# The last batch's group norm and channel part: bonus and shift added on TensorE, the gate scaled beforehand, stores on two queues, mixes and end by halves

**Trace summary.** How to read it: one execution, slowest core, us unless ns; L and a number is a source line. 1 busy time by engine, 2 the same in 40 slices (tenths; PEclk the granted TensorE clock), 3 DMA queues, 4 the chain that set the end, 5 groups by cost and what they waited for, 6 DMA issues and landing times.

```text
span 2144.5 us, 28707 instructions
## 1 busy us (share of the span) xinstructions
PE 1916.2 (89%) x11012; PEld 1310.8 (61%) x11012; DVE 1440.3 (67%) x2431; ACT 865.2 (40%) x2023; POOL 501.3 (23%) x242
## 2 busy tenths in 40 slices
PE   6789999999999997888999999999999999985726
PEld 4566666666667664665757666667667576654413
DVE  3366667667667542257878789689778787794852
ACT  3465666666666733222332332432323322322111
POOL 2233334333333311201202212112122122121000
PEclk9789999999999999898999999999999999997868
DMA  7000000000002113455554654645636546334130
GB/s 208 25 1 26 11 35 15 22 26 11 26 11 74 40 64 99 162 187 167 167 178 151 204 168 148 213 150 167 207 128 198 179 145 217 125 115 154 40 98 30
DMA packets 157456, 235.30 MB, mean 110 GB/s; under 512 B 25272, under 2 KB 73144, under 8 KB 157320
## 3 DMA queue, kind: packets, MB, share of 16 engines
q1 hardware_dynamic: 131720, 212.47, 30.2%
q10 hardware_dynamic: 25600, 20.99, 3.1%
HBM read 191.48 MB, written 41.96 MB: 109 GB/s over the span
## 4 chain that ended last, share of the span: by engine, by line
PE 41%; DVE 7%; issue 4%; DMA 2%; ACT 2%; POOL 2%; ACTq 1%; POOLq 0%; SPq 0%; DVEq 0%
PE b_f_bank L1748 9%; PE b_a_bank L1771 8%; PE b_f_bank L1738 7%; PE b_c_bank L1781 7%; DVE b_ring L2016 3%; PE b_c_bank L1771 2%; PE b_y_bank L1831 2%; DVE b_ring L2005 2%; PE b_a_bank L1804 1%; PE b_a_bank L1870 1%; POOL b_mixed L1661 1%; DMA b_o<-b_o_all 1%; PE b_c_bank L1790 1%; DMA b_o_all<-b_osum 1%; DVE b_ring L2023 1%
## 5 line engine op out<-in xcount | busy, mean ns | idle before, releaser
L409 POOL TENSOR_TENSOR a_prob<-a_prob,a_rowinv 128x1024 f32<-128x1024 f32 x128 | 242.2, 1893 | 507.6 <-DVE a_rowinv L864 507.6
L1096 ACT ACTIVATE a_prob<-a_score,a_low 128x256 f32<-128x256 f32 x512 | 253.6, 497 | 228.5 <-DVE a_low L856 228.4
L2016 DVE TENSOR_TENSOR_SCAN b_ring<-b_ws,b_ring 128x1028 f32<-128x1028 f32 x128 | 314.5, 2498 | 3.0
L1771 PE MATMUL b_a_bank<-b_mixed,b_shared 128*128 128x256 f32 x768 | 195.3, 417 | 55.6 <-issue 51.0
L1771 PEld LDWEIGHTS b_a_bank<-b_mixed,b_shared 128*128 128x128 f32 x768 | 161.8, 212 | 85.8 <-issue 58.4
L1738 PE MATMUL b_f_bank<-k_hT_early,k_w_early 128*128 128x256 f32 x896 | 209.9, 389 | 4.1 <-DVE k_enc_early L2069 2.9
L1748 PE MATMUL b_f_bank<-k_w_early 128*128 128x512 f32 x448 | 200.2, 597 | 0.0
L856 DVE CUSTOM_DVE_ANT_0 a_score<-a_score,a_fill 128x256 f32<-128x256 f32 x512 | 196.7, 448 | 4.8 <-DVE a_score L843 0.3
L1738 PEld LDWEIGHTS b_f_bank<-k_hT_early,k_w_early 128*128 128x128 f32 x896 | 169.8, 193 | 43.2 <-issue 21.9
L2005 DVE TENSOR_TENSOR b_ring<-b_ks,b_vs 128x2048 f32<-128x2048 f32 x64 | 182.8, 2856 | 14.9 <-issue 13.7
L1661 POOL TENSOR_TENSOR b_mixed<-b_mixed,b_xaT 128x1024 f32<-128x1024 f32 x40 | 115.0, 2893 | 332.5 <-DVE b_mixed L2033 332.5
(11 more groups left out here) (165 smaller groups left out, 2930.7 us busy)
## 6 DMA issues: line engine op xcount, KB each, us to landing
k_w_early<-in_w_dram SPq DMA_DIRECT2D x64, 1024.0 KB, 5.3
b_vs<-b_v_all SPq DMA_DIRECT2D x32, 512.0 KB, 4.4
b_shared<-in_Wv_dram SPq DMA_DIRECT2D x8, 1024.0 KB, 6.5
b_shared<-in_Wk_dram SPq DMA_DIRECT2D x8, 1024.0 KB, 5.2
b_shared<-in_Wg_dram SPq DMA_DIRECT2D x8, 1024.0 KB, 10.3
b_shared<-in_Wo_dram SPq DMA_DIRECT2D x8, 1024.0 KB, 6.0
b_shared<-in_Wfk_dram SPq DMA_DIRECT2D x8, 1024.0 KB, 5.2
b_shared<-in_Wfv_dram SPq DMA_DIRECT2D x8, 1024.0 KB, 5.3
```

Source lines behind the costliest of these rows:

```text
L409: nc.gpsimd.tensor_tensor(two, two, inv.to_broadcast([P, 2 * TT, SEQ]), ALU.mult)\
L1096: last = nc.scalar.activation(prob[:, slot, a * SEQ:(a + 1) * SEQ], score[:, j, a * SEQ:(a + 1) * SEQ], ACT.Exp, bias=low[:, head, a:a + 1 ...
L1771: last = nc.tensor.matmul(tile(name, k)[:, m * SEQ:(m + 1) * SEQ], w[:, c, (2 * k + m) * P:(2 * k + m + 1) * P], act[:, c, :], start=(c == ...
L2016: last = nc.vector.tensor_tensor_scan(x_, flat(ws[:, :, :]), x_, 0.0, ALU.mult, ALU.add)
```

**Starting point.**

| what | value |
|---|---|
| median of three runs | 2142.84 us (2141.49 to 2145.29) |
| the profiled execution's own time | 2146.19 us |
| its span in the trace | 2144.5 us |
| TensorE busy, share of the span | 89% |
| VectorE busy, share of the span | 67% |
| mean granted TensorE clock | 0.948 of full |

**Task.**

```python
# u: bonus per channel; r, k, v, w, g: projections of mixed rows; s: 16x16 state of each of 32 heads
def step(s, rkvw):
    r_t, k_t, v_t, w_t = rkvw
    a = k_t[..., :, None] * v_t[..., None, :]
    out = jnp.einsum('bhi,bhij->bhj', r_t, u * a + s)
    s = a + w_t[..., :, None] * s
    return (s, out)
_, out = jax.lax.scan(step, s0, rkvw)
og = out.reshape(b, l, h, s_)
m = og.mean(-1, keepdims=True)
va = ((og - m) ** 2).mean(-1, keepdims=True)
og = ((og - m) / jnp.sqrt(va + 1e-05)).reshape(b, l, e) * gn_w + gn_b
x1 = x + og * g @ Wo.T
xc = _ln(x1, ln2_w, ln2_b)
sx2 = jnp.concatenate([state[:, 0:1] - xc[:, :1], xc[:, :-1] - xc[:, 1:]], axis=1)
xk2 = xc + sx2 * ffn_maa_k
xr2 = xc + sx2 * ffn_maa_r
rr = jax.nn.sigmoid(xr2 @ Wfr.T)
kk = jnp.square(jax.nn.relu(xk2 @ Wfk.T))
return x1 + rr * (kk @ Wfv.T)
```

**Modification.** For batch 7 alone (LAST) the part behind the recurrence is done in another way:

- The first four steps' sums are stored as soon as they are copied out; of the second half two tiles are stored from ScalarE's queue and two from SyncE's. The residual xr is loaded ahead of o.
- ScalarE makes z = g/2, and from it sx = z * gn_b and g = z * gn_w, while the steps run.
- TensorE adds dev_head times bv and dev_head times o in one bank, and adds sx times Wo in the banks of the projection; GpSimd does nothing here.
- Squares, Ln and Exp go by halves of 512 columns, and a Ln of a small column stands ahead of them. VectorE makes deviation times g and then times the inverse root, by halves, and each half is projected when it is there.
- Residual and statistics go by halves of rows. The shift is on VectorE, by halves, each followed by the mixes for kk; the mixes for rr come after and have a count of their own.
- VectorE's step 5 stands ahead of batch 6's gating. For batch 7 the gating, the last sum and the store go by halves.

```diff
@@ -1368,6 +1368,12 @@
+        LAST = BATCH - 1
+        def tail_tile(name, k):
+            return BANKS[{"wo": "f", "var": "a"}[name]][k]
         class Round:
@@ -1436,8 +1442,10 @@
-        o_in = Tally(sem("o_in"), 2, 16)
-        c_in = Tally(sem("c_in"), 2, 16)
+        bv_in = Tally(sem("bv_in"), 1, 16)
+        o_in = Tally(sem("o_in"), 1, 16)
+        g_in = Tally(sem("g_in"), 1, 16)
+        xr_in = Tally(sem("xr_in"), 1, 16)
         o_made = Tally(sem("o_made"), 1)
...
@@ -1473,6 +1481,10 @@
                 body(Round(STAGES[i:], STAGES[i - 1:], BATCH - 1 + i))
+        def scan_rows(s):
+            return o_dram[s, :, :].rearrange("(h u j) (e t) -> j e h u t", h=N_HEADS, j=JCOLS, e=2)
@@ -1548,7 +1560,12 @@
                     load_shared("Wk", (d, "kv", 1) if d is not None else (a - 1, "k", 1) if a > 0 else None)
-                if d is not None:
+                if d == LAST:
+                    for k in range(TT):
+                        sp.wait_ge(out_made.sem, out_made.at(d, k + 1))
+                        alone(sp)
+                        sp.dma_start(out_dram[d, k * P:(k + 1) * P, :], xr[:, k, :]).then_inc(out_out.sem, 16)
+                elif d is not None:
                     sp.wait_ge(out_made.sem, out_made.at(d, 1))
@@ -1559,12 +1576,26 @@
                         alone(sp)
-                    sp.dma_start(bv[:, :, :], bv_dram[s, :, :].rearrange("(c p) t -> p c t", p=P)).then_inc(o_in.sem, 16)
-                    sp.dma_start(g[:, :, :], g_dram[s, :, :].rearrange("(c p) t -> p c t", p=P)).then_inc(c_in.sem, 16)
+                    sp.dma_start(bv[:, :, :], bv_dram[s, :, :].rearrange("(c p) t -> p c t", p=P)).then_inc(bv_in.sem, 16)
+                    sp.dma_start(g[:, :, :], g_dram[s, :, :].rearrange("(c p) t -> p c t", p=P)).then_inc(g_in.sem, 16)
                     load_shared("Wo", (a, "k", 1) if a is not None else (d, "kv", 1))
                 if f is not None:
                     next_ff(1)
                     next_ff(2)
+                def load_last():
+                    sp.wait_ge(out_out.sem, out_out.at(s, 0))
+                    alone(sp)
+                    sp.dma_start(xr[:, :, :], x3_dram[s, :, :].rearrange("(a p) n -> p a n", p=P)).then_inc(xr_in.sem, 16)
+                    sp.wait_ge(osum_made.sem, osum_made.at(s, 2))
+                    alone(sp)
+                    for m in range(JMOD // 2, JMOD):
+                        sp.dma_start(scan_rows(s)[m // 2, m % 2, :, STEPS // 2:STEPS, :],
+                                     osum[m * N_HEADS:(m + 1) * N_HEADS, STEPS // 2:STEPS, :]).then_inc(o_out.sem, 16)
+                    sp.wait_ge(o_out.sem, o_out.at(s, 1) + 16 * JMOD)
+                    alone(sp)
+                    sp.dma_start(o[:, :, :], o_dram[s, :, :].rearrange("(c p) t -> p c t", p=P)).then_inc(o_in.sem, 16)
                 if a is not None:
...
@@ -1647,7 +1680,7 @@
             pipeline(sp, body)
-            sp.wait_ge(out_out.sem, out_out.at(BATCH - 1, 1))
+            sp.wait_ge(out_out.sem, out_out.at(LAST, TT))
...
@@ -1834,6 +1868,45 @@
+            def group_norm_last(s):
+                def deviation(src, k, first):
+                    return nc.tensor.matmul(tile("dev", k)[:, :], dev_head[:, :], flat(src[:, 2 * k:2 * k + 2, :]),
+                                            start=first, stop=not first)
+                def output(src, a, cs, first, done):
+                    for c in cs:
+                        last = nc.tensor.matmul(tail_tile("wo", a)[:, :], src[:, c, a * P:(a + 1) * P], wo[:, c, :],
+                                                start=first and c == 0, stop=done and c == CG - 1)
+                    return last
+                pe.wait_ge(bv_in.sem, bv_in.at(s, 1))
+                for k in range(2):
+                    pe.wait_ge(*bank_free(s, "dev", k))
+                    deviation(bv, k, True)
+                wo = loaded("Wo", s)
+                pe.wait_ge(yn_made.sem, yn_made.at(s, 2))
+                pe.wait_ge(*emptied(s, "f2", 7))
+                for a in range(TT):
+                    output(sx, a, range(CG), True, False)
+                pe.wait_ge(o_in.sem, o_in.at(s, 1))
+                for k in range(2):
+                    deviation(o, k, False).then_inc(full_sem("dev"), 1)
+                pe.wait_ge(*emptied(s, "bonus", 1))
+                for k in range(2):
+                    pe.wait_ge(*emptied(s, "dev", k))
+                    for m in range(2):
+                        last = nc.tensor.matmul(tail_tile("var", k)[:, m * SEQ:(m + 1) * SEQ], mean_head[:, :],
+                                                sq[:, 2 * k + m, :], start=True, stop=True)
+                    last.then_inc(full_sem("var"), 1)
+                for k in range(2):
+                    pe.wait_ge(yg_made.sem, yg_made.at(s, k + 1))
+                    for a in range(TT):
+                        last = output(o, a, (2 * k, 2 * k + 1), False, True)
+                        if k == 1:
+                            last.then_inc(full_sem("wo"), 1)
             def first_weights():
@@ -1860,6 +1933,7 @@
                 if d is not None:
+                    pe.wait_ge(xr_made.sem, xr_made.at(d, 2))
                     project(d, "rr", W["Wfr"], g)
@@ -1938,12 +2012,14 @@
                     gate((0,))
-                if s is not None:
+                if s == LAST:
+                    group_norm_last(s)
+                elif s is not None:
                     pe.wait_ge(o_made.sem, o_made.at(s, 1))
                     by_group(s, "dev", lambda cg: dev_head[:, :], lambda cg: o[:, cg, :])
                 if a is not None:
                     gate((0,) if f is not None else (1,))
-                if s is not None:
+                if s is not None and s != LAST:
                     pe.wait_ge(sq_made.sem, sq_made.at(s, 1))
...
@@ -2058,6 +2134,48 @@
+            def finish_last(s):
+                dve.wait_ge(yn_made.sem, yn_made.at(s, 2))
+                for k in range(2):
+                    dve.wait_ge(*emptied(s, "dev", k))
+                    nc.vector.tensor_tensor(flat(o[:, 2 * k:2 * k + 2, :]), tile("dev", k)[:, :],
+                                            flat(g[:, 2 * k:2 * k + 2, :]), ALU.mult).then_inc(y_made.sem, 1)
+                for k in range(2):
+                    dve.wait_ge(y_made.sem, y_made.at(s, k + 1))
+                    dve.wait_ge(rstd_made.sem, rstd_made.at(s, k + 1))
+                    x_ = flat(o[:, 2 * k:2 * k + 2, :])
+                    nc.vector.tensor_tensor(x_, x_, flat(sq[:, 2 * k:2 * k + 2, :]), ALU.mult).then_inc(yg_made.sem, 1)
+                dve.wait_ge(xr_in.sem, xr_in.at(s, 1))
+                for k in range(TT):
+                    dve.wait_ge(*filled(s, "wo", k))
+                    nc.vector.tensor_tensor(xr[:, k, :], tail_tile("wo", k)[:, :], xr[:, k, :], ALU.add)\
+                        .then_inc(empty_sem("wo"), 1)
+                    dve.wait_ge(*emptied(s, "wo", k))
+                    nc.vector.bn_stats(stats[:, 1, k, :], xr[:, k, :]).then_inc(c_links.sem, 1)
+                dve.wait_ge(c_links.sem, c_links.at(s, TT))
+                alone(dve)
+                for k in range(TT):
+                    last = nc.vector.bn_aggr(meanvar[:, 1, k, :], stats[:, 1, k, :])
+                last.then_inc(c_var.sem, 1)
+                ln_apply(s, 1, xr, flat(sq[:, :, :]).rearrange("p (a n) -> p a n", a=TT), c_links, c_std, c_h)
+                for k in range(2):
+                    dve.wait_ge(*emptied(s, "xcT", k))
+                    two = slice(2 * k, 2 * k + 2)
+                    nc.vector.tensor_tensor(sx2[:, two, :], xcT[:, two, 0:SEQ], xcT[:, two, 1:SEQ + 1],
+                                            ALU.subtract).then_inc(sx2_made.sem, 1)
+                    dve.wait_ge(sx2_made.sem, sx2_made.at(s, k + 1))
+                    for cg in (2 * k, 2 * k + 1):
+                        last = nc.vector.scalar_tensor_tensor(out=bv[:, cg, :], in0=sx2[:, cg, :],
+                                                              scalar=col("ffn_maa_k", cg), in1=xcT[:, cg, 1:SEQ + 1],
+                                                              op0=ALU.mult, op1=ALU.add)
+                last.then_inc(xr_made.sem, 1)
+                for cg in range(CG):
+                    last = nc.vector.scalar_tensor_tensor(out=g[:, cg, :], in0=sx2[:, cg, :],
+                                                          scalar=col("ffn_maa_r", cg), in1=xcT[:, cg, 1:SEQ + 1],
+                                                          op0=ALU.mult, op1=ALU.add)
+                last.then_inc(xr_made.sem, 1)
             def take_ff2(f, i):
@@ -2091,6 +2209,8 @@
                     shift_pair(a, (0, 1), 0)
+                if s == LAST:
+                    step(s, 5)
                 if d is not None:
@@ -2099,15 +2219,20 @@
                                                        op0=ALU.add, op1=ALU.mult).then_inc(empty_sem("kv"), 1)
```

(73 more changed lines are left out.)

**Forecast.** The prediction took the last batch's end as a chain without overlap, where each microsecond saved counts in full: 5 + 12.5 + 0.65 + 3.4 + 1.1 = 22.6 us; with something kept for new handovers, 2121 us, range 2115 to 2128.

**Effect.** Change in run time: -1.0%.

The changed kernel took 2122.17 us, median of four runs (2112.17 to 2126.47), beside 2143.95 us for the kernel before in four runs (2141.49 to 2145.29): ratio 0.9895, 95% interval 0.9875 to 0.9914. It is faster by about 22 us.

A forecast was written before the change was run, and what follows sets the result against it.

The forecast's parts named there:

- Step 5 ahead of the gating: Scan stage of the last batch: VectorE's step 5 starts near 2030 instead of 2037.72, gating following; about 5 us less.
- Group norm and stores: Last batch, stores through output projection: earlier deviation 3.3 us, variance by halves 2.4, one multiply 5, shorter Wo; about 12.5 us less.
- The added projection (g/2 times gn_b, times Wo) ends behind the landing of o: TensorE after the last row sum: bonus part and shift projection, about 1.8 + 9.1 us, end some 2 us behind o.
- Wo in 8 us because of the shorter idle ahead of it: Last batch's output projection: follows a shorter idle, so takes 8 us where it took 9.1.
- Channel part and end: Last batch: statistics under the projection 0.65 us, xcT to first kk matmul 3.4, end by halves 0.6 and smaller store 0.5.
- The clock staying at 1.2 GHz through the longer row of projections: Rival on TensorE: about 14.5 us per 4096 columns, five adding some 31 us, ending at 2152 us; given little weight.

**Why the prediction was right.**

The kernel came out at 2122.17 us where 2121 was forecast. That the two lie 1.2 us apart is in part luck: the four runs lay 14 us apart, and the same kernel had a median of 2117.98 us on a second chip (before: 2142.10). The parts of the sum, below, are what can be checked. The main cause is that the arithmetic between the last row sum of batch 7 and the end of its Wo projection no longer passes from engine to engine in whole tiles: with that arithmetic alone put back, this stretch grew from between 23.6 and 27.2 us (four traces, two of them of kernels that differ elsewhere) to 37.1 us and the kernel from 2117.98 to 2128.28 us. It is the larger part of about 24 us that the last two rounds lost. How much each of its parts brought (the products made ahead, the halves, the one multiply) is read from pieces of the traces; no run takes them apart. Each kernel, before and changed, was traced twice; where two numbers stand for one, they are from these two traces.

- **Step 5 ahead of the gating, 5 us forecast: right.** From batch 6's first kk matmul to the last row sum it took 56.1 and 57.2 us before and 51.4 and 51.2 after. With step 5 alone put back it took 56.7 us, with VectorE idle for 2.56 and 2.67 us ahead of the two gating instructions again, and the kernel took 2125.12 us.
- **Group norm and stores, about 12.5 us forecast: right, a little small.** The stretch lost 14.1 us between the first traces and 12.7 between the second ones. The forecast's own pieces (3.3, 2.4, 5 and 1.1 for Wo) add up to 11.8 and not 12.5. By pieces: it gave 3.3 us up to the end of the deviation, and it was 4.7 (15.8 to 11.1) and 3.5 (15.7 to 12.2). From there to the inverse root of the first half 2.4 were forecast and 2.3 and 3.8 came (6.9 to 4.6, 8.4 to 4.6); in the second trace of before the averages of the squares took 3.45 us and not 1.98. From the root to Wo 5 were forecast and 5.0 and 5.1 came (5.9 to 0.9 and to 0.8). The table load ahead of Ln, which the early Ln was to take away, was not on the chain before either: it ran from 2084.38 to 2085.66 and TensorE was busy until 2085.99. Whether the halves need the early Ln was not tested. The load ahead of Exp (1.28 us) is on the chain before and after. The stores brought little by themselves: with the arithmetic alone put back they left the stretch 0.6 and 1.8 us shorter than before.
- **The added projection (g/2 times gn_b, times Wo) ends behind the landing of o, about 2 us forecast: the overhang was there, but as a cost it did not show.** TensorE was through 2.3 and 3.5 us after o had landed. Two errors met in it: the part of bv and this projection took 9.4 and 10.5 us together and not 10.9, and o landed about 7.1 us behind the last row sum and not 8.6, which is what the forecast comes to. With this projection left out the stretch still took 24.9 us. TensorE then had the deviation of o at a granted clock of 0.57, in 3.38 us and not 1.72, and Wo took 8.85. The forecast had the deviation at full clock and so had counted both sides.
- **Wo in 8 us because of the shorter idle ahead of it: size right on the average, the reason only half.** With 3.5 us of idle ahead it took 7.15, 7.15, 8.55, 8.85 and 10.03 us in five traces, 8.3 on the average; with 9.6 us of idle it took 8.93, 8.98 and 9.11 in three. So the long idle always left Wo to begin at 1.2 GHz, and the short one only sometimes; the length of the idle time alone does not set the duration (below).
- **Channel part and end, 0.65 + 3.4 + 1.1 us forecast: right in the traces.** From the end of Wo to kk 12.0 us became 8.3, and from kk to the end 27.8 became 26.4, 5.1 us together. With these parts put back alone both returned (12.0 and 27.6), but the medians moved by only 1.0 us (2117.98 and 2118.94, four runs each), and runs of one kernel lie up to 14 us apart, so the whole time confirms neither 5 us nor zero.
- **Left out: the mixes for rr ahead of kk, 1.6 us.** The split of their count lets the kk matmul of every batch start sooner, and not of batch 7 alone. Ahead of batch 6's kk the four mixes (1.59 us) are gone from the chain of waits. No run had this alone. From the start of the mixes for kk to the last row sum it took 59.4 and 60.5 us before and still 58.4 in the changed kernel with step 5 put back, which fits. Counted in full, it brings the pieces to about 25.5 us, and the medians give 21.8 in one comparison and 24.1 in the other.
- **The clock staying at 1.2 GHz through the longer row of projections, 14.5 us for each: it didn't happen.** In every trace of the changed kernel the added projection took 6.87 us, kk of batch 7 between 8.66 and 9.16, and rr and kv together 13.75. The worst case was one Wo that was granted 0.50 for its first 5.8 us and took 10.03.

The 34 us between the first two traces were not all the change's. About 8.6 us of them lie ahead of the altered work of the last two rounds: the mixes of batch 6 ended their kk half at 2009.2 before and 2000.6 after. When the kernel before was run again, it ended them at 2002.4, and the changed kernel, run again, at 2004.5. The separate count for rr is in the earlier rounds too; these traces show no steady gain from it there.

**What to carry to other kernels.**

At the end of a program nothing overlaps, so read the chain of waits there as a list of handovers and ask of each what it could do ahead of the data that is late: scale the gate, add in TensorE's bank what is linear, cut the tile in two. Look also at what an engine's fixed order makes it wait for ahead of its own longest work: moving one step past a wait gave 5 us, and no cost showed in the traces. When a change of 1% sits in the last 130 us, compare stretches of the traces from a common instruction, and not spans, which wander by more than some parts are worth.

**What the runs showed of the hardware.**

The granted clock at one and the same place differed from run to run, with the same instructions and idle time ahead. Busy times and clock by windows (PE, PEld, DVE, ACT, POOL, then PEclk, DMA share, GB/s): first the kernel after, from the idle time ahead of Wo to its end.

```profile
2065.00:2068.40 3.40, 0.00 (x0) 0.00 (x0) 0.66 (x2) 3.35 (x5) 0.00 (x0) 1.00 0.00 0
2068.50:2072.00 3.50, 3.50 (x8) 1.61 (x9) 0.53 (x1) 0.95 (x1) 0.00 (x0) 1.00 0.00 0
```

Then the same place in the run with step 5 put back:

```profile
2075.00:2078.40 3.40, 0.00 (x0) 0.00 (x0) 0.63 (x2) 3.31 (x5) 0.00 (x0) 0.87 0.00 0
2078.50:2083.00 4.50, 4.49 (x6) 1.91 (x7) 0.56 (x1) 0.99 (x1) 0.00 (x0) 0.50 0.00 0
2083.00:2085.00 2.00, 2.00 (x5) 0.88 (x4) 0.00 (x0) 0.00 (x0) 0.00 (x0) 0.67 0.00 0
```

And in the run without the added projection:

```profile
2068.55:2072.00 3.45, 0.00 (x0) 0.00 (x0) 0.72 (x2) 3.40 (x5) 0.00 (x0) 1.00 0.00 0
2072.03:2076.00 3.97, 3.97 (x6) 1.79 (x7) 0.54 (x1) 0.97 (x1) 0.00 (x0) 0.62 0.00 0
```

In the first the clock stayed full through the idle time (1.00, that is 2.4 GHz) and Wo took 7.15 us; in the second it fell within it (0.87) and was at 1.2 GHz for the first 5.8 us of Wo, which took 10.03. In the third it was full through the whole idle time and fell to 1.2 GHz only 1 us into Wo, which took 8.85; so a full clock in the idle time does not promise a fast Wo. In the changed kernel run again it was 0.93 in the idle time and 0.60 in the first 3.6 us of Wo, and Wo took 8.55 us. So this one place is worth up to 2.9 us. The Trainium skill, page "TensorE: Matmul & The Clock Gate", section "What's actually happening", says that the number of slow matmuls at a start differs between runs of the same kernel; the traces agree (2.49 and 3.62 us for the same part of bv).

Taking four stores' issue from one queue to two, with half the bytes in each (the other half is stored earlier), brought o's landing from 9.6 and 9.4 us behind the last row sum to 7.5 and 7.2 (the latter two in the runs with the group norm back and without the added projection). The Trainium skill, page "DMA: Bandwidth & Descriptors", section "Rules for kernel authors", says that spreading issues over engines saves sequencer time only. The rows agree as far as they go: three issues ahead of the last store took 1.9 us of the chain before and one took 0.4 in the run without the added projection, which is 1.5 of the 2.2 us; the rest is that the last store, with half its bytes, took 2.10 us from issue to landing where it had taken 2.67. A store's issue itself also became shorter (0.63 us before, 0.41 after, medians), and no run took the two queues apart from the half stores.
